# Value projections as whole-array matmuls, and TensorE's middle bodies in a loop

## The edit

A value block is projected by one matmul with all of its up to 128 context rows as columns of the array, where before each 32 of them were a matmul of their own. On TensorE the body of j = 1 stays written out; the bodies j = 2 to 14 become one body in a loop, in which the values that the waits compare with are worked out from the loop's register. The banks then alternate by the turn's number in the body (the number of turns in a body is even).

```diff
             for i in range(4 * g, min(4 * g + 4, NB)):
                 k0, n = KBL[i]
                 o = (i - 4 * g) * P
-                for m in range(0, n, 32):
-                    rows = min(32, n - m)
-                    mm = PE.matmul(ps[m:m + rows, bank, o:o + P], ctx_sb[u][:, k0 + m:k0 + m + rows], w("x_wv"),
-                                   start=True, stop=True)
+                mm = PE.matmul(ps[0:n, bank, o:o + P], ctx_sb[u][:, k0:k0 + n], w("x_wv"), start=True, stop=True)
             return mm
...
             if i == 0:
-                values = turn(j, 3) if u else turn(j - 1, 15) if j else AHEAD - 5
-                pe.wait_ge(s["turn_out"], values + 3)
+                if u:
+                    pe.wait_ge(s["turn_out"], turn(j, 3) + 3)
+                elif isinstance(j, int):
+                    pe.wait_ge(s["turn_out"], (turn(j - 1, 15) if j else AHEAD - 5) + 3)
+                else:
+                    pe.wait_ge(s["turn_out"], turn(j, -1) + 3)
...
-            mm = pe_keys(u, c, 6 + n % 2) if keys else pe_values(u, c, 6 + n % 2)
+            bank = 6 + (n if isinstance(n, int) else t) % 2
+            mm = pe_keys(u, c, bank) if keys else pe_values(u, c, bank)
...
-                if j < 2 and k < EARLY:
+                if isinstance(j, int) and j < 2 and k < EARLY:
...
-            for j in range(1, HALF - 1):
+            pe_body(pe, 1)
+            with pe.Fori(2, HALF - 1) as j:
                 pe_body(pe, j)
             pe_body(pe, HALF - 1, last=True)
```

## The program it belongs to

```python
q = (query @ Wq + bq).reshape(B, Nq, H, D).transpose(0, 2, 1, 3)
k = (key_value @ Wk + bk).reshape(B, Nkv, H, D).transpose(0, 2, 1, 3)
v = (key_value @ Wv + bv).reshape(B, Nkv, H, D).transpose(0, 2, 1, 3)
attn = jnp.einsum('bhqd,bhkd->bhqk', q, k) * scale
attn = jnp.clip(attn, -CLAMP, CLAMP)
attn = jax.nn.softmax(attn, axis=-1)
...
x = jnp.einsum('bhqk,bhkd->bqhd', attn, v).reshape(B, Nq, Cq)
return x @ Wo + bo
```

## Baseline

| what | value |
|---|---|
| time, median of 3 | 956.0 us (950.13 to 958.46) |
| the profiled execution's own time | 953.09 us |
| its span | 951.3 us |
| TensorE matmuls (PE) | 826.9 us busy, 87% of the span, 15910 records |
| TensorE weight loads (PEld) | 563.9 us busy, 15910 records |
| VectorE / ScalarE / GpSimd | 506.4 / 493.2 / 91.9 us busy |
| products with values, L452 | 6656 records, 234.9 us busy |
| scores, L488 | 3328 records, 137.1 us busy |
| value projections, L367 | 3264 records, 116.5 us busy, mean 277 ns |
| key projections, L357 | 1024 records, 110.3 us busy, mean 523 ns |
| mean granted TensorE clock | 0.953 |

### One profiled run, no edit

One profiled execution on the slowest core, in us unless ns is written; L12 is line 12 of the kernel. 1 busy time (PEld: TensorE's weight loads), 2 busy tenths in 40 slices (PEclk: granted clock), 3 DMA queues, 4 the chain that ended last, 5 costly groups with the idle time before them and its releaser, 6 DMA issues.

```text
span 951.3 us, 35522 instructions
## 1 busy us (share of the span) xinstructions
PE 826.9 (87%) x15910; PEld 563.9 (59%) x15910; DVE 506.4 (53%) x812; ACT 493.2 (52%) x552; POOL 91.9 (10%) x70
## 2 busy tenths in 40 slices
PE   6799999999899989999999899969656669977977
PEld 2457677667577677677677576735212245456466
DVE  3765744544535535535445445247699663354564
ACT  2156677767667667677667677823300122241522
POOL 2000000000000000000000000000256420000000
PEclk9999999999999999999999999989797799997989
DMA  7588587887796895896887797301100000000001
GB/s 201 134 261 192 128 193 174 174 183 169 152 196 150 170 193 140 177 206 148 165 186 174 156 194 166 93 3 42 26 0 0 0 1 1 0 1 1 0 1 45
DMA packets 88400, 109.31 MB, mean 115 GB/s; under 512 B 10048, under 2 KB 83776, under 8 KB 88000
## 3 DMA queue, kind: packets, MB, share of 16 engines
q1 hardware_dynamic: 88256, 107.09, 50.3%
HBM read 78.20 MB, written 27.28 MB: 111 GB/s over the span
## 4 chain that ended last, share of the span: by engine, by line
PE 71%; DVE 19%; issue 6%; DMA 2%; ACT 1%; DVEq 0%; SPq 0%; ACTq 0%
PE PS L452 17%; PE PS L367 11%; PE PS L488 11%; PE PS L357 10%; DVE arena L1223 4%; PE PS L244 4%; DVE arena L1215 3%; DVE arena L377 2%; DVE arena L379 2%; PE PS L684 2%; PE PS L252 2%; DMA arena<-ctx_t 2%; PE PS L231 2%; PE PS L425 2%; PE PS L933 1%
## 5 line engine op out<-in xcount | busy, mean ns | idle before, releaser
L527 ACT ACTIVATE arena<-PS 128x1024 f32<-128x1024 f32 (+1 forms) x416 | 403.0, 1021 | 195.3 <-PE PS L488 195.1
L452 PE MATMUL PS<-arena 128*32 128x128 f32 x6656 | 234.9, 274 | 15.1 <-issue 15.1
L452 PEld LDWEIGHTS PS<-arena 128*32 128x32 f32 x6656 | 191.8, 110 | 62.0 <-issue 52.4
L415 DVE COPY arena<-PS 128x512 f32<-128x512 f32 (+1 forms) x128 | 74.1, 589 | 185.0 <-PE PS L367 185.0
L488 PE MATMUL PS<-arena 64*128 64x128 f16 (+1 forms) x3328 | 137.1, 220 | 10.2 <-issue 7.3
L488 PEld LDWEIGHTS PS<-arena 64*128 64x128 f16 (+1 forms) x3328 | 98.4, 97 | 53.4 <-issue 31.1
L377 DVE TENSOR_SCALAR arena<-PS,WA 128x512 f16<-128x512 f32 (+1 forms) x128 | 81.0, 633 | 92.2 <-PE PS L357 92.0
L367 PE MATMUL PS<-WA,arena 96*32 96x128 f32 (+1 forms) x3264 | 116.5, 277 | 7.7 <-issue 5.3
L357 PE MATMUL PS<-arena,WA 96*32 96x512 f32 (+1 forms) x1024 | 110.3, 523 | 11.2 <-DMA arena<-ctx_t 8.1
L367 PEld LDWEIGHTS PS<-WA,arena 96*32 96x32 f32 (+1 forms) x3264 | 84.3, 109 | 22.9 <-issue 7.2
L432 POOL TENSOR_TENSOR arena<-arena,WA 128x512 f16<-128x512 f32 x32 | 33.3, 1041 | 555.5 <-PE PS L452 528.6
(11 more groups left out here) (181 smaller groups left out, 702.9 us busy)
## 6 DMA issues: line engine op xcount, KB each, us to landing
arena<-k_turn SPq DMA_DIRECT2D x256, 128.0 KB, 4.1
arena<-ctx_t SPq DMA_DIRECT2D x32, 600.4 KB, 6.2
arena<-k_turn SPq DMA_DIRECT2D x128, 144.2 KB, 4.1
k_turn<-arena SPq DMA_DIRECT2D x128, 128.0 KB, 3.0
k_turn<-arena SPq DMA_DIRECT2D x64, 144.2 KB, 2.9
WB<-w_b SPq DMA_DIRECT2D x1, 3402.5 KB, 13.9
arena<-arena SPq DMA_DIRECT2D x12, 128.0 KB, 2.4
X<-x_t SPq DMA_DIRECT2D x1, 1024.0 KB, 8.8
```

The lines of the kernel that those rows point to most:

```text
L415: return V.tensor_copy(v_sb[u][0:rows, 4 * g:4 * g + n, :, 0:16], ps[0:rows, bank, 0:n * P].rearrange("p (n h m) -> p n h m", n=n, h=PAIRS))
L452: mm = PE.matmul(ps[32 * c:32 * c + 32, 4 + u, r * P:(r + 1) * P], v_sb[u][0:rows, i, h, :], p_sb[buf][0:rows, h * P:(h + 1) * P], start=( ...
L527: A.activation(p_sb[P_RING[NB * u + i]][0:rows, :].rearrange("p (a n) -> p a n", a=2), ps[0:rows, 2 * par:2 * par + 2, :], ACT.Exp, scale= ...
```

## A guess before measuring

The prediction took TensorE, short of instructions, to bound the attention stretch. Ending stalls would save 35 us and the loop's returns take back 12, so 23 us gained: near 932 us, with a range of 905 to 972 us.

## Measured

The edit cost 4.2% of the run time.

The changed kernel took 997.6 us (median of 4, 986.53 to 999.83) where the kernel before took 956.0 us (950.13 to 958.46). The ratio is 1.042, with a 95% interval of 1.033 to 1.051: slower. The profiled execution took 998.3 us and its span is 996.5 us.

A forecast was written before the change was run, and what follows sets the result against it.

The forecast's parts named there:

- TensorE bounds the stretch: Attention stretch, 100 to 600 us: TensorE's idle time is nearly all "issue", short of instructions rather than of data.
- a shorter stream ends most of the stalls: TensorE's bodies: 152 fewer instruction pairs each, about a sixth of the stream; stalls lose 2.2 to 3 us a body.
- the value arithmetic gains nothing: Value turns: 8 whole-array records take about 1.06 us, where 32 records of four blocks took 1.08 us.
- a return costs 1 us: TensorE's loop: the jump at each of 12 returns costs half of the stall seen, taking back 12 us in all.
- register arithmetic hides: Ahead of the waits in TensorE's loop: the arithmetic fits where a value turn now has spare issue time.
- The forecast's strongest way to a slower kernel: TensorE's loop: each return costs about 3.5 us, arithmetic 1 us a body, half the inner stalls stay; about 997 us.

## Looking back

### Why the prediction was wrong

The forecast was 932 us, faster than the 956.0 of the kernel before; measured were 997.6 us, slower. (The forecast's sum, 956 less 23, gives 933.)

**The main cause of the loss** is the return of TensorE's loop. At every second of the 12 returns TensorE stood still while instructions were fetched again: no instruction packet had moved from 160 to 194 us, and three moved in the 7 us behind the first stalled return. Such a return, called missed below, cost 7.6 us idle on average (45.8 us in six), then 3.4 us in a stretch of slower matmuls (the granted clock was 0.50 from 201 to 212 us). Six times 11 us are 66 us. The same kernel with the loop's first instruction moved to the start of a fetch block took 930.1 us instead of 997.6, with 35 instruction packets instead of 89 and no such wait, 67.5 us less; with the head at slot 216 of a block it took 996.9 us in its one run, with 89 packets and six such waits.

**That TensorE bounds the stretch and is short of instructions in it, and that a shorter stream ends most of the stalls: right.** In the profile of before, the waits that the summary lists for TensorE from 100 to 600 us are 28.1 us, all of them "issue". The body of the kernel before took 36.2 us on average (seven bodies, 318.56 to 571.78 us). Without stalls it would be about 33.2 us by estimate (34.3, measured, less the 1.1 us by which whole-array turns are longer), so about 3 us a body, 42 us over 14 bodies, went to stalls. With whole-array values alone, all bodies written out, the average body was 35.2 us, of which 34.3 are the body without a stall; so the shorter stream ended about 2 of the 3 us, and the kernel took 936.8 us beside 960.35. The last 0.9 us went with the loop: apart from the six stalled returns no wait for instructions was left in its bodies.

**That the value arithmetic gains nothing: nearly right, but it costs.** The forecast put 8 whole-array matmul records at the same time as 32 records in 32-column groups, by the distance of 0.112 us at which the norm's whole-array matmuls follow each other (one of them lasts 0.275 us by the median, so their records overlap). Inside a turn that distance holds: from the second to the eighth record it is 0.67 us. But the second record starts 0.21 us behind the first, and the next group 0.20 us behind the last record. So a turn takes 1.09 us from its start to the start of the next group where it was 0.90 us before, and six turns in each of 16 bodies make 18 us that the sum did not have. A row of whole-array matmuls alone, as in the norm, does not show what its edges between 32-column groups cost.

**That a return costs 1 us, 12 us in all: this is the step that failed.** It was set at half of a stall of 2.09 us from the straight stream, with no row behind it. A return is either free or 11 us. Six at 11 us are 66 us where the sum had 12. The idle time came in two pieces, one ahead of the head and one near the start of the next block of instructions, by the estimate below (5.62 and 1.06 us at the first one), and a slow stretch followed. The first piece alone (5.2 to 6.5 us) was longer than the straight stream's stall of 2.09 us; why, no run shows.

**That register arithmetic hides: right.** In the loop without misses a body is 34.31 us, and 34.32 us is the body without a stall in the kernel that has no loop.

The sum with these terms (the 42 partly an estimate): 956 us, less 42 for stalls, plus 18 for the value turns, plus 66 for the returns, is 998 us; measured were 997.6.

**The forecast's strongest way to a slower kernel** named 997 us, and the time is that, but by luck: it had every return pay 3.5 us, 1 us of arithmetic a body and half of the inner stalls left. In fact half of the returns pay, three times as much, the arithmetic pays nothing, and the value turns pay 18 us that it did not name. Its number was met by terms that happen to sum to the same.

**Which loops miss** goes with the block count. Instructions were fetched in blocks, one a packet of 256 instructions: 19 packets fewer for 4864 instructions fewer when the values alone were made whole-array. A packet is 16.4 KB (1.46 MB in 89). The slot is the place of the loop's first instruction, its head, in its block. The looped body has 1601 instructions by the program (four for each fp32 matmul, two for each fp16 one). From slot 0 it touches 7 blocks: none of the 12 returns stalled, and one packet moved from 160 to 560 us. From slot 216 it touches 8 and missed at every second return. Without the hint, 7 or 8 blocks decided. The changed kernel has its second piece of the stall 43 instructions behind the head, which by estimate puts its head near slot 213: also 8 blocks. The run with the head placed at slot 216 bears the estimate out: there the next block begins 40 instructions behind the head, and the second piece came about 39 behind it. With 32-column values the body has about 1905 instructions, and by its second piece of the stall, 51 instructions behind the head, it lies near slot 205 and touches 9 blocks: all 12 returns missed, at 44.3 us a body and 1051.9 us in all.

Why 8 blocks are one too many stays open; no run shows it. A missed return goes with nine packets (89 less 35 are 54, in six), one more than the blocks of the body. A hint which names the jump also ended the misses at 8 blocks (931.3 us, 35 packets). And in the changed kernel the return behind the products at 239.93 us did not stall, no packet moved from 240 to 274 us, and the return at about 275 us stalled again.

### What to carry to other kernels

Before putting a long body of an engine in a loop, count its instructions and the fetch blocks that they touch from where the head lies: on TensorE here, a body over 7 blocks (of 256 instructions each) was free at every return, and one over 8 cost 11 us at every second one. Place the head at the start of a block, or give the return a prefetch hint; either turned a loss of 4% into a gain of about 3%. Where an engine's idle time says "issue", look at the packets of the instruction queue in that window.

### What the runs showed of the hardware that was not expected

- The misses alternated. A loop of 8 blocks missed at 6 of 12 returns. Nine instruction packets moved in the body that began with a miss (194 to 240 us) and none in the one after it (240 to 274 us), whose end stalled again. A loop of about 1905 instructions, 9 blocks by the estimate above, missed at all 12.
- The loop whose instructions did not move again left TensorE fewer waits than the straight code: with the head at slot 0 only one "issue" wait, of 1.2 us, was left from 130 to 600 us; the same matmuls written out had seven in that stretch, the longest of 2.05 us, and took 936.8 us (934.07 to 942.14) against 930.1 (929.62 to 930.95).
- Whole-array fp32 matmuls between 32-column groups took 0.19 us more a turn than the 32-column form with four times as many records (1.09 against 0.90 us), and all of it lay at the edges of the group: records followed each other after 0.112 us inside it, but after 0.21 us behind its first record, and the next group started 0.20 us behind its last.
